# Queries of the second attention block by seven half-block products for eight, spread over the quarters

## The chip, the cores and the metric

The program runs on one core of a Trainium2 chip. The metric is the device time of one execution in microseconds. All inputs and outputs lie in the chip's main memory (HBM); on-chip data lies in SBUF (128 partitions), and matrix products are summed in eight PSUM banks of 128 x 512 fp32 numbers. The engines that work here are TensorE (PE in the profile), VectorE (DVE), ScalarE (ACT), GpSimd (POOL) and SyncE (SP, which here only starts DMA transfers). Each engine runs its own list of instructions in order; they wait for one another on counting semaphores.

## The reference, cut to what matters

One decoder layer on 8 x 128 tokens of 512 numbers: a self-attention block (convolution, 16 heads of 64, projection), then a cross-attention block with 32 heads of 128 numbers, then a routed low-rank network. The change touches the cross-attention:

```python
x = _rmsnorm(hidden_states, ln_weight)              # of the layer-normed rows
h_q = (x @ w_q.T).reshape(b, lq, H, DH)             # H = 32, DH = 128, D = 512
h_k = (key_value_states @ w_k.T).reshape(b, lk, H, DH)
h_v = (key_value_states @ w_v.T).reshape(b, lk, H, DH)
score = jnp.einsum('bqhd,bkhd->bhqk', h_q, h_k) + position_bias[None]
score = jnp.where(m, score, -jnp.inf)
score = jnp.where(m, jax.nn.softmax(score, axis=-1), 0.0)
attn = jnp.einsum('bhqk,bkhd->bqhd', score, h_v).reshape(b, lq, H * DH)
out = attn @ w_out.T
return hidden_states + out
```

## The kernel before, in words

**Numbers in two parts.** Large products are made from operands split into a high half (a copy rounded to the matrix format fp32r) and a remainder (the number minus its high half). A product of two such operands is three matmuls, `three` (L1402 to L1404): high by high, remainder by high, high by remainder. So each weight that is used needs a high half and a remainder in SBUF.

**Stages.** The self-attention runs up to about 172 us of the trace. Then the keys of all 32 heads are made for all tokens, by `keys_of`: the matrices are cut in two by two blocks, two heads at a time, and the four result tiles come from seven half-size products `A11, A12, S2, S3, A22, S1, S4` instead of eight; the sums between weights are made on GpSimd, the sums between results on VectorE. Key tiles (128 x 512 numbers, one head and four of the eight batches) are written to HBM and read back later. This stage ends at about 350 us.

**The quarters.** After it come 64 steps, called quarters here and `quarter` in the code, numbered c = 8 g + q with eight groups g of four heads each; a quarter is one head for four batches. On TensorE a quarter of the loop is, in this order: the scores (L1646, 4 matmuls in plain fp32), the products of probabilities and values of the quarter before (L1664, `values_out`), the query tile of the next quarter (`queries`, 12 matmuls, read out of bank J0 by ScalarE into `qt`), a value tile for the next group (`xvalues`, 12 matmuls into bank J1), and the output projection of the quarter before (12 matmuls into four banks). VectorE takes the row maxima (L1219), divides by the row sums (L1229, L1231, L1234), turns 32 x 32 blocks (L1255, L1261), makes the remainder of the head's output (`low_half`, L1248), which the output projection waits for, and adds finished outputs to `acc` (L1274) in the first and the fifth quarter of a group. ScalarE takes exponentials (L814), the high half of the head's output (L819), copies the query tile (L823), moves 12 turned blocks (L847) and copies the value tile (L852). GpSimd adds mask and position bias for the next quarter (L457).

**Weights.** A group needs four value, four query and four output weight tiles; SyncE loads them through a ring of four slots, and VectorE splits them (`split`: a cast, L1283, then the remainder, L921). Ring slots are freed in order by the count `w_lo` of remainders made.

**The last group.** Group 7 makes no values; its quarter 4 makes column sums of the low-rank weights instead. From quarter 5 on (c = END + 1) the steps are written out one by one and mixed with the first half of the low-rank network.

## Time and profile before

| | |
|---|---|
| device time, three runs | 1007.45 us median (1007.11 to 1007.45) |
| profiled execution, device time | 1007.86 us |
| its span, first to last instruction | 1005.5 us |
| VectorE busy | 677.2 us, 67% |
| ScalarE busy | 598.5 us, 60% |
| GpSimd busy | 252.2 us, 25% |
| TensorE weight loads busy | 827.5 us, 82% |

A share is busy time over the span. TensorE's matmuls overlap, so its busy time does not count work but the time in which at least one matmul was under way. In the rows, "us" after a start is how long an instruction, or several merged ones (x2, x12), took; square brackets give the idle time of the engine just before it and what ended that.

### The profile page before, as it was taken

Reading aid. Unit: us, or ns where it says so; the run is one execution under the profiler, and the core shown is the slowest. Engines: PE = TensorE matmul, PEld = TensorE weight load, DVE = VectorE, ACT = ScalarE, POOL = GpSimd, SP = SyncE. Lnnn points to the kernel's source line nnn. Section 1 sums busy time; section 2 is a strip of 40 time slices with the busy share of each in tenths; the row PEclk is TensorE's granted clock in tenths of the full one; section 3 lists DMA queues with packets and bytes.
Section 4 is the critical chain, followed back from the end, with each engine's and each line's share of the span. In section 5 each row is a group of like instructions: output and inputs, shape, how many; then the busy total and the mean of one; then the engine's idle time right before and its main releaser. Section 6 shows DMA issues by size and latency. Waiting matters only on the chain.

```text
span 1005.5 us, 17422 instructions
## 1 busy us (share of the span) xinstructions
PE 988.3 (98%) x5340; PEld 827.5 (82%) x5340; DVE 677.2 (67%) x2132; ACT 598.5 (60%) x1926; POOL 252.2 (25%) x271
## 2 busy tenths in 40 slices
...
DMA packets 52594, 84.17 MB, mean 84 GB/s; under 512 B 7232, under 2 KB 14400, under 8 KB 52544
## 3 DMA queue, kind: packets, MB, share of 16 engines
...
q8 instruction: 26, 0.43, 0.2%
...
## 4 chain that ended last, share of the span: by engine, by line
PE 78%; POOL 1%; DMA 1%; ACT 1%; issue 1%; DVE 1%; POOLq 0%; ACTq 0%; DVEq 0%; SPq 0%
PE bank L1402 22%; PE bank L1403 22%; PE bank L1404 22%; PE bank L1646 5%; PE bank L1664 5%; PE bank L1729 1%; PE bank L1745 1%; ACT pt L847 0%; PE bank L1410 0%; DMA ring<-in_ctx_t 0%; DMA keys<-kt_b 0%; DMA kt_b<-keys 0%; PE bank L1762 0%; PE bank L1721 0%; PE bank L1750 0%
## 5 line engine op out<-in xcount | busy, mean ns | idle before, releaser
L847 ACT COPY pt<-blocks 32x128 f32<-32x128 f32 x720 | 213.6, 297 | 15.3 <-DVE blocks L1255 6.3
L457 POOL TENSOR_TENSOR bm<-maskb,pb 128x512 f32<-128x512 bf16 x64 | 75.3, 1177 | 549.1 <-DVE nmx L1219 549.1
L814 ACT ACTIVATE sc<-sc,nmx 128x128 f32<-128x128 f32 x256 | 99.8, 391 | 114.0 <-DVE nmx L1219 114.0
L1219 DVE CUSTOM_DVE_ANT_0 sc<-bank,bm 128x128 f32<-128x128 f32 x256 | 58.9, 286 | 79.1 <-issue 77.8
L1402 PE MATMUL bank<-r_x,r_a 128*128 128x512 f32 x256 | 105.1, 411 | 0.0
L1402 PE MATMUL bank<-r_q,r_o 128*128 128x512 f32 x256 | 100.4, 392 | 0.5 <-DVE r_o L1248 0.5
L1402 PE MATMUL bank<-r_q,r_c 128*128 128x512 f32 x256 | 99.9, 390 | 0.9 <-POOL r_q L485 0.9
L1403 PE MATMUL bank<-r_x,r_a 128*128 128x512 f32 x256 | 99.9, 390 | 0.0
L1404 PE MATMUL bank<-r_x,r_a 128*128 128x512 f32 x256 | 99.9, 390 | 0.0
L1404 PE MATMUL bank<-r_q,r_o 128*128 128x512 f32 x256 | 99.7, 389 | 0.0
L1403 PE MATMUL bank<-r_q,r_c 128*128 128x512 f32 x256 | 99.6, 389 | 0.0
L1403 PE MATMUL bank<-r_q,r_o 128*128 128x512 f32 x256 | 99.6, 389 | 0.0
L1404 PE MATMUL bank<-r_q,r_c 128*128 128x512 f32 x256 | 99.6, 389 | 0.0
L1261 DVE STREAM_TRANSPOSE pt<-sc 32x128 f32<-32x128 f32 x240 | 71.3, 297 | 2.5
L823 ACT COPY qt<-bank 128x512 f32<-128x512 f32 x63 | 37.0, 587 | 57.8 <-PE bank L1404 57.8
L1664 PE MATMUL bank<-pt,vals 128*128 128x128 f32 x480 | 63.5, 275 | 0.5 <-ACT pt L847 0.5
L711 ACT ACTIVATE sc<-sc,nmx 128x128 f32<-128x128 f32 x128 | 49.9, 392 | 19.9 <-DVE nmx L1081 19.9
L756 ACT ACTIVATE r_a<-sraw 128x256 fp32r<-128x256 f32 x64 | 26.6, 417 | 56.6 <-PE bank L1404 46.4
L1664 PEld LDWEIGHTS bank<-pt,vals 128*128 128x128 f32 x480 | 58.5, 192 | 0.8 <-ACT pt L847 0.7
L1402 PEld LDWEIGHTS bank<-r_q,r_o 128*128 128x128 f32 x256 | 48.0, 188 | 11.5 <-DVE r_o L1248 1.5
L1402 PEld LDWEIGHTS bank<-r_q,r_c 128*128 128x128 f32 x256 | 48.0, 188 | 11.4 <-POOL r_q L485 1.4
L1404 PEld LDWEIGHTS bank<-r_x,r_a 128*128 128x128 f32 x256 | 48.0, 188 | 10.2
...
## 6 DMA issues: line engine op xcount, KB each, us to landing
...
```

What stands on the lines that cost most here:

```text
L457: nc.gpsimd.tensor_tensor(bm[:, q % 2, :, :], maskb[:, HB * n:HB * n + HB, :], pb[:, h, :].unsqueeze(1).broadcast_to((P, HB, P)), ALU.add)\
L711: nc.scalar.activation(t, t, ACT.Exp, scale=-1.0, bias=nmx[:, i % 2, k:k + 1], accum_out=sums[:, i % 2, k:k + 1]).then_inc(s_exp, 1)
L814: nc.scalar.activation(t, t, ACT.Exp, scale=-1.0, bias=nmx[:, 0, b:b + 1], accum_out=sums[:, 0, b:b + 1]).then_inc(xs_exp, 1)
L823: nc.scalar.copy(qt[:], J0[:, :]).then_inc(xq_sb, 1)
L847: ins = nc.scalar.copy(pt_b[j * SQ:(j + 1) * SQ, :, i * SQ:(i + 1) * SQ], turned_in[i * SQ:(i + 1) * SQ, j, :, :])
L1219: nc.vector.tensor_tensor_reduce(scb[:, b, :], SX[:, b * P:(b + 1) * P], bm[:, q % 2, b, :], -1.0, BIG, ALU.add, ALU.min, nmx[:, 0, b:b + ...
L1261: ins = nc.vector.transpose(pt_b[t, :, t], scb[t, :, t])
L1402: nc.tensor.matmul(dst, a(0), w(0), start=first, stop=False)
L1403: nc.tensor.matmul(dst, a(1), w(0), start=False, stop=False)
L1404: return nc.tensor.matmul(dst, a(0), w(1), start=False, stop=last)
L1646: ins = nc.tensor.matmul(SX[:, t], qt[:, t], ks[q % 2][:, t], start=True, stop=True)
L1664: ins = nc.tensor.matmul(TX[:, t], vals[:, np_, b, hp * P:(hp + 1) * P], pt[:, 0, t], start=True, stop=True)
```

## The change

The keys' scheme is used for the queries too. The query tiles of the first four heads are made whole, ahead of the quarters; those of the other 28 heads come from 14 steps of seven half-size products. One step covers four quarters: quarter 1 and 5 of a group hold the products A11 and A12, 2 and 6 hold S2 and S3, 3 and 7 hold A22 and S1, 4 and 8 hold S4 alone. The first product stands between the scores and `values_out`, the second between `xvalues` and the output projection. All use bank J0. Result tiles are written to HBM (`queries`) and read back two quarters ahead of use. Query weights no longer pass through the ring; they go to a tile `qw` of their own. The small tiles of the low-rank network's weights are loaded near the end instead of at the start.

GpSimd makes the sums between query weights (`query_sums`, four operations of 128 x 256, in quarters 4 and 8), three of the four sums between token blocks (`token_sums`, 14 operations of 128 x 512, once, after the keys) and the remainders of the value weights (`value_weights`, four of 128 x 512, in quarter 4), of which VectorE still makes the high halves. At the end of the self-attention some splitting of value weights moves from ScalarE and GpSimd to VectorE, and the last half-block of probabilities is normed on VectorE instead of GpSimd. The loop over groups covers 1 to 5 instead of 1 to 6, and group 6 is written out.

```diff
+Q_STEP = [("A11", "A12"), ("S2", "S3"), ("A22", "S1"), ("S4", None)]
+Q_SLOT = {"A11": 0, "A12": 1, "S2": 2, "S3": 3, "A22": 0, "S1": 1, "S4": 2}
+Q_OLD = {"A11": ("A22", 1), "A12": ("S1", 1), "S2": ("S4", 1), "S3": ("S3", 1), "A22": ("A11", 0), "S1": ("A12", 0),
+         "S4": ("S2", 0)}
+Q_TAKEN = {"A12": "c1", "S2": "C11", "S3": "u2", "A22": "u3", "S1": "C21", "S4": "u4"}
+QP = XH // 2 - 2
...
+def step(g, q):
+    return 2 * g + (q - 1) // GROUP, Q_STEP[(q - 1) % GROUP]
...
+            def first_store(d):
+                sp.wait_ge(xq_sb, d + 1)
+                sp.dma_start(ques[d], hb[d % 3]).then_inc(xq_st[d % 3], 16)
+            for d in range(2, 8):
+                first_store(d)
...
+                    sp.wait_ge(q_st[m], 32 * g + 16 * ahead)
+                sp.dma_start(qts[(q + 1) % 2][:, :], tile_at(ques, 8 * g + q + 1))\
...
+            def query_store(m, r, p):
+                sp.wait_ge(q_dv, 7 * r + KEY_SUMS[m])
+                sp.dma_start(tile_at(ques, p + GROUP * (int(m[2]) - 1) + int(m[1]) - 1), q_out[m]).then_inc(q_st[m], 16)
...
-                    .then_inc(s_odd, 1)
+                if i < ITEMS - 1:
+                    pool.wait_ge(s_rcp, 2 * i + 2)
+                    t = sc[:, i % 2, 1, :, :]
...
                         .then_inc(w_lo, 1)
-                if i >= ITEMS - 2:
-                    for h in range(2 * (i - ITEMS + 2), 2 * (i - ITEMS + 2) + 2):
...
+            def query_sums(r):
+                first = isinstance(r, int) and r == 0
+                for u in range(2):
...
+                if not first:
+                    pool.wait_ge(qw_lo, 7 * (r - 1) + KEY_HALF["S4"] + 1)
+                nc.gpsimd.tensor_tensor(q_raw("S4"), q_raw("A12"), q_raw("S2"), ALU.subtract).then_inc(qs_raw, 1)
...
+                if kt:
+                    pool.wait_ge(tx_lo, 1)
+                put(t1, x_part(0, 1, kt, 0), x_part(0, 0, kt, 0), ALU.subtract)
+                pool.wait_ge(tx_raw_rdy, n + 1)
+                put(t1, t1, x_part(0, 1, kt, 1), ALU.add)
+                pool.wait_ge(tx_raw_rdy, n + 2)
+                put(t1, t1, x_part(0, 0, kt, 1), ALU.subtract)
+                pool.wait_ge(tx_raw_rdy, n + 3)
+                if kt:
...
+            pool.wait_ge(k_dv, joined("C12", KP - 1))
+            token_sums(0)
+            query_sums(0)
+            token_sums(1)
+            def value_weights(g):
+                for h in range(GROUP):
+                    pos = LOOPED + h
+                    pool.wait_ge(w_hi, PER_LOOP * g + pos + 1)
+                    nc.gpsimd.tensor_tensor(w_r["v"][:, 1, h, :], ring[:, slot_of(pos), :],
+                                            w_r["v"][:, 0, h, :].bitcast(F32), ALU.subtract).then_inc(w_lo, 1)
 
             def group(g, last):
                 for q in range(1, 9):
...
+                    if q == GROUP and not last:
+                        query_sums(2 * g + 1)
+                    if q == 8 and not last and not (isinstance(g, int) and g == GROUPS - 2):
+                        query_sums(2 * g + 2)
...
+            def first_queries(d):
...
+                act.wait_ge(xq_mm, d + 1)
...
+                    if d > 4:
+                        act.wait_ge(xq_st[d % 3], 16)
+                    dst = hb[d % 3]
+                nc.scalar.copy(dst, bank[d % 2][:, :]).then_inc(xq_sb, 1)
...
+            def token_hi(m, kt, raw, n):
...
+                nc.scalar.activation(tx[m][:, 0, kt, :], tx_raw[m], ACT.Copy).then_inc(tx_hi, 1)
+            def query_hi(name, r):
+                if name[0] == "S":
+                    act.wait_ge(qs_raw, 4 * r + int(name[1]))
+                else:
+                    u = int(name == "A22")
+                    act.wait_ge(qw_ld[u], 16 * r + 16)
...
+            def query_first(r):
+                act.wait_ge(q_mm, 7 * r + 1)
+                if isinstance(r, int) and r == 0:
+                    act.wait_ge(xq_st[0], 32)
+                else:
+                    act.wait_ge(q_st["C12"], 16 * r)
+                nc.scalar.copy(q_x, J0[:, :]).then_inc(q_c1, 1)
...
+            def quarter(g, q, back, tail=False):
+                c = 8 * g + q
+                making = not (isinstance(g, int) and g == GROUPS - 1)
+                if not (isinstance(c, int) and c == 0):
+                    probabilities(c)
+                if making and q and step(g, q)[1][0] == "A11":
+                    query_first(step(g, q)[0])
                 if back:
                     head_hi_out(c - 1)
-                if isinstance(c, int) and c == 1:
-                    first_quarters_split(*FIRST_SPLITS[c])
-                queries(c + 1)
+                if making:
+                    r, names = next_halves(g, q)
+                    for name in names:
...
+            first_quarters_split(9, 10)
+            first_queries(2)
+            first_quarters_split(10, 12)
+            token_hi("T1", 0, tx_raw_rdy, 3)
+            first_queries(3)
+            token_hi("T2", 0, tx_raw_rdy, 5)
+            probabilities(0)
+            first_queries(4)
+            token_hi("T4", 0, tx_raw_rdy, 7)
+            first_queries(5)
+            moves(0)
+            token_hi("T1", 1, tx_raw_rdy, 10)
+            first_queries(6)
+            token_hi("T2", 1, tx_raw_rdy, 12)
+            first_queries(7)
+            token_hi("T4", 1, tx_raw_rdy, 14)
             quarter(0, 0, False)
...
+            def token_lo(m, kt, n):
+                dve.wait_ge(tx_hi, n)
+                nc.vector.tensor_tensor(tx[m][:, 1, kt, :], tx_raw[m], tx[m][:, 0, kt, :].bitcast(F32), ALU.subtract)\
+                    .then_inc(tx_lo, 1)
+            def third_sum(kt):
+                t = tx_raw["T3"]
+                if kt:
+                    dve.wait_ge(tx_lo, 7)
+                nc.vector.tensor_tensor(t, x_part(1, 1, kt, 0), x_part(0, 1, kt, 0), ALU.subtract).then_inc(t3_raw, 1)
...
+            def query_lo(name, r):
+                if name == "A22":
+                    dve.wait_ge(qs_raw, 4 * r + 4)
+                dve.wait_ge(qw_hi, 7 * r + KEY_HALF[name] + 1)
+                nc.vector.tensor_tensor(q_w[:, Q_SLOT[name], 1, :], q_raw(name), q_w[:, Q_SLOT[name], 0, :].bitcast(F32),
+                                        ALU.subtract).then_inc(qw_lo, 1)
...
+                elif name == "S2":
+                    put("u2", q_x, q_x)
+                elif name == "S3":
+                    if first:
+                        dve.wait_ge(xq_st[1], 32)
+                    else:
+                        dve.wait_ge(q_st["C22"], 16 * r)
+                    put("u3", q_y, q_x, "u2")
+                elif name == "A22":
+                    dve.wait_ge(q_st["C11"], 16 * r + 16)
+                    put("C21", q_z, q_y, "u3")
+                elif name == "S1":
+                    put("C22", q_y, q_y)
+                    put("u4", q_x, q_x)
...
-                        low_half(c)
-                    if isinstance(c, int) and c == 2:
-                        group_rest(*FIRST_SPLITS[c])
...
+            def quarter_end(g, q):
+                if isinstance(g, int) and g == GROUPS - 1:
+                    return
+                r, names = next_halves(g, q)
+                for name in names:
+                    if name:
+                        query_lo(name, r)
+                if q and step(g, q)[1][1]:
+                    query_sum(step(g, q)[1][1], step(g, q)[0])
 
...
-                    quarter(c, q, True, True, adds)
+                    quarter(g, q, True, True, adds)
+                    if isinstance(c, int) and c == 1:
+                        third_sum(1)
+                        token_lo("T3", 1, 8)
+                    quarter_end(g, q)
...
+            token_lo("T4", 0, 3)
+            third_sum(0)
+            token_lo("T1", 1, 4)
+            token_lo("T2", 1, 5)
+            token_lo("T4", 1, 6)
+            quarter_end(0, 0)
+            token_lo("T3", 0, 7)
...
+            def query_product(name, r):
+                pe.wait_ge(qw_lo, 7 * r + KEY_HALF[name] + 1)
+                if name == "A11":
+                    if not isinstance(r, int) or r:
+                        pe.wait_ge(q_dv, 7 * r)
+                elif name == "A12":
+                    pe.wait_ge(q_c1, r + 1)
+                else:
+                    pe.wait_ge(q_dv, 7 * r + KEY_SUMS[Q_TAKEN[name]])
...
+                if isinstance(r, int) and r == 0 and isinstance(src, str):
...
-                first = isinstance(c, int) and c < 2
-                if back and not first:
-                    values_out()
-                if n_next == 0:
-                    pe.wait_ge(w_lo, PER_GROUP * g + G0 + PER_GROUP * ((q + 1) // 8) + SLOT["q"][h_next] + 1)
-                if first:
-                    pe.wait_ge(k_dv, joined("u3", KP - 1))
-                queries(J0, h_next, n_next)
-                if back and first:
+                if not (isinstance(c, int) and c == 0):
+                    scores(g, q)
+                if making:
+                    query_product(step(g, q)[1][0], step(g, q)[0])
+                if back:
...
-                    if q == GROUP:
-                        pe.wait_ge(w_lo, at + PER_GROUP + GROUP)
-                    xvalues(J1[:, :], HB * (1 - n) + q % GROUP)
+                    xvalues(J1[:, :], HB * (1 - n) + q % GROUP, LOOPED + PER_LOOP * g if q == GROUP else None)
                 else:
                     column_sums()
+                if making and step(g, q)[1][1]:
+                    query_product(step(g, q)[1][1], step(g, q)[0])
...
+                    if isinstance(c, int) and c == 1:
+                        pe.wait_ge(xq_sb, 8)
                     if q <= GROUP:
-                        pe.wait_ge(w_lo, at + SLOT["o"][hp] + 1)
+                        pe.wait_ge(w_lo, G0 + SLOT["o"][hp] + 1 if isinstance(g, int) and g == 0
+                                   else LOOPED + PER_LOOP * (g - 1) + GROUP + hp + 1)
...
 
+            for d in range(1, 8):
+                first_queries(d)
+                if d == 2:
+                    scores(0, 0)
```

GpSimd's list around quarter 4 of group 0, before (rows L457 are the bias and mask of the next quarter):

```order
L457 TENSOR_TENSOR bm<-maskb,pb 128x512 [waits pb_ld3,xs_max]
L457 TENSOR_TENSOR bm<-maskb,pb 128x512 [waits pb_ld0,xs_max]
L457 TENSOR_TENSOR bm<-maskb,pb 128x512 [waits pb_ld1,xs_max]
L457 TENSOR_TENSOR bm<-maskb,pb 128x512 [waits pb_ld2,xs_max]
L457 TENSOR_TENSOR bm<-maskb,pb 128x512 [waits pb_ld3,xs_max]
```

The same place now; L561 is that same bias and mask, L758 the value remainders, L696 to L703 the weight sums:

```order
L561 TENSOR_TENSOR bm<-maskb,pb 128x512 [waits pb_ld0,xs_max]
L758 TENSOR_TENSOR r_q<-ring,r_q 128x512 [waits w_hi] x4
L561 TENSOR_TENSOR bm<-maskb,pb 128x512 [waits pb_ld1,xs_max]
L696 TENSOR_TENSOR sraw<-qw 128x256 [waits qw_lo,qw_ld1,qw_ld0]
L698 TENSOR_TENSOR sraw<-sraw,qw 128x256 [waits qs_raw]
L699 TENSOR_TENSOR sraw<-qw 128x256
L703 TENSOR_TENSOR sraw<-qw,sraw 128x256 [waits qw_lo,qs_raw]
L561 TENSOR_TENSOR bm<-maskb,pb 128x512 [waits pb_ld2,xs_max]
```

Four remainders stand ahead of the bias of quarter 5, and four sums behind it, where nothing stood.

VectorE's list at the end of quarter 3 of group 0, before, from the norming on (L1234) to the maxima of quarter 4 (L1217):

```order
L1234 TENSOR_TENSOR sc<-sc,rinv 128x512 [waits xs_rcp]
L1255 STREAM_TRANSPOSE blocks<-sc 128x512 [waits xs_norm]
L1248 TENSOR_TENSOR r_o<-bank,r_o 128x512 [waits xo_hi]
L1261 STREAM_TRANSPOSE pt<-sc 32x4x32 x4
L1283 CAST r_q<-ring 128x512 [waits w_ld1,xv_mm]
L921 TENSOR_TENSOR r_q<-ring,r_q 128x512 [waits w_hi]
L1283 CAST r_q<-ring 128x512 [waits w_ld2]
L921 TENSOR_TENSOR r_q<-ring,r_q 128x512 [waits w_hi]
L1283 CAST r_q<-ring 128x512 [waits w_ld3]
L921 TENSOR_TENSOR r_q<-ring,r_q 128x512 [waits w_hi]
L1283 CAST r_q<-ring 128x512 [waits w_ld0]
L921 TENSOR_TENSOR r_q<-ring,r_q 128x512 [waits w_hi]
```

And now, where L1481 is a remainder of a query weight half and L1489 a sum of query results out of bank J0:

```order
L1558 TENSOR_TENSOR r_o<-bank,r_o 128x512 [waits xo_hi]
L1582 STREAM_TRANSPOSE pt<-sc 32x4x32 x4
L1481 TENSOR_TENSOR r_a<-sraw,r_a 128x256 [waits qw_hi]
L1489 TENSOR_TENSOR sc<-sc,bank 128x512 [waits q_mm]
L1489 TENSOR_TENSOR sc<-sc,bank 128x512
L1606 CAST r_q<-ring 128x512 [waits w_ld1,xv_mm]
L1606 CAST r_q<-ring 128x512 [waits w_ld2]
L1606 CAST r_q<-ring 128x512 [waits w_ld3]
L1606 CAST r_q<-ring 128x512 [waits w_ld0]
L1531 MEMSET scratch 128x1 [waits xp_own,bm_rdy,xs_mm]
```

The four remainders have left VectorE's list, and a remainder and two sums have come ahead of the casts.

ScalarE's list between the keys and the first full quarter, before (L808 is the copy of the first query tile, L852 of a value tile, L814 exponentials):

```order
L618 ACTIVATE r_q<-ring 128x512 [waits w_ld0,k_mm]
L808 COPY qt<-bank 128x512 [waits xq_mm]
L814 ACTIVATE sc,sums<-sc,nmx 128x128 [waits xs_max] x4
L823 COPY qt<-bank 128x512 [waits xq_mm]
L847 COPY pt<-blocks 32x4x32 [waits k_st_C21,xb_rdy,k_dv,k_mm]
L847 COPY pt<-blocks 32x4x32 x11
L852 COPY vals<-bank 128x512 [waits xv_mm]
```

Now the end of that stretch, from the moved blocks of quarter 0 on; L987 copies a whole query tile, L998 makes the high half of a token sum from `tx_raw`, L1012 that of a query weight half:

```order
L1046 COPY pt<-blocks 32x4x32 x11
L998 ACTIVATE r_a<-vals 128x512 [waits k_mm,tx_raw_rdy]
L987 COPY sc<-bank 128x512 [waits xq_st0,xq_mm]
L998 ACTIVATE t<-vals 128x512 [waits k_mm,tx_raw_rdy]
L987 COPY sc<-bank 128x512 [waits xq_st1,xq_mm]
L998 ACTIVATE r_a<-vals 128x512 [waits k_mm,tx_raw_rdy]
L1012 ACTIVATE r_a<-qw 128x256 [waits xq_mm,qw_ld0] x2
L1071 COPY vals<-bank 128x512 [waits tx_lo,xv_mm]
```

The weight halves of the first half-size products (L1012) stand behind the last of the token sums.

## Rows read from the trace of the kernel before

**Rows 1.** Page, busy time: engine, us, share, matmuls.
```profile
PE 988.3 (98%) x5340; PEld 827.5 (82%) x5340; DVE 677.2 (67%) x2132; ACT 598.5 (60%) x1926; POOL 252.2 (25%) x271
```

**Rows 2.** Waits of TensorE from 430 us on: total, times, longest.
```profile
PE bank L1402 <- DVE r_o L1248: 0.5, 1, 0.5
```

**Rows 3.** Timeline, TensorE, one quarter: start, us.
```profile
646.58 1.05 PE L1646 MATMUL bank<-kt,qt 128*128 128x128 f32 x8
...
647.47 1.06 PE L1664 MATMUL bank<-pt,vals 128*128 128x128 f32 x8
648.28 0.48 PE L1402 MATMUL bank<-r_x,r_a 128*128 128x512 f32 x1
...
656.54 1.05 PE L1646 MATMUL bank<-kt_b,qt 128*128 128x128 f32 x8
```

**Rows 4.** Timeline, TensorE, quarters 0 to 2.
```profile
349.72 1.05 PE L1646 MATMUL bank<-kt,qt 128*128 128x128 f32 x8
350.53 0.48 PE L1402 MATMUL bank<-r_x,r_a 128*128 128x512 f32 x1
...
360.31 1.05 PE L1664 MATMUL bank<-pt,vals 128*128 128x128 f32 x8
361.12 0.48 PE L1402 MATMUL bank<-r_q,r_c 128*128 128x512 f32 x1
...
377.66 1.05 PE L1646 MATMUL bank<-kt_b,qt 128*128 128x128 f32 x8
```

**Rows 5.** Timeline, VectorE, GpSimd and ScalarE, the quarter of rows 3.
```profile
649.90 0.16 DVE L1231 TENSOR_TENSOR rinv<-rinv,anyv 128x4 f32<-128x4 f32 x1
650.10 0.69 DVE L1234 TENSOR_TENSOR sc<-sc,rinv 128x512 f32<-128x512 f32 x1
...
651.46 0.65 DVE L1248 TENSOR_TENSOR r_o<-bank,r_o 128x512 fp32r<-128x512 f32 x1
...
653.30 0.43 DVE L1283 CAST r_q<-ring 128x512 fp32r<-128x512 f32 x1
...
648.78 1.17 POOL L457 TENSOR_TENSOR bm<-maskb,pb 128x512 f32<-128x512 bf16 x1 [8.57 <-DVE nmx L1219]
...
651.91 3.69 ACT L847 COPY pt<-blocks 32x128 f32<-32x128 f32 x12
```

**Rows 6.** Timeline, GpSimd and VectorE, two overlaps; then GpSimd's casts, ns min/median/max.
```profile
203.96 0.74 POOL L516 TENSOR_TENSOR sraw<-ring 128x256 f32<-128x256 f32 x1 [1.99 <-DVE r_a L1127]
204.31 0.67 DVE L1127 TENSOR_TENSOR r_a<-sraw,r_a 128x256 fp32r<-128x256 f32 x1
...
183.97 1.74 POOL L503 TENSOR_TENSOR vals<-ring 128x512 f32<-128x512 f32 x1
184.48 1.78 DVE L1122 TENSOR_TENSOR t<-kt,t 128x512 fp32r<-128x512 f32 x1
...
L423 POOL CAST r_a<-ring x8: 609/612/2704, 16.7 to 33.1; 128x512 fp32r<-128x512 f32 x8
```

**Rows 7.** Timeline, GpSimd and TensorE, end of the self-attention.
```profile
171.62 2.50 POOL L485 TENSOR_TENSOR r_q<-ring,r_q 128x512 fp32r<-128x512 f32 x2
...
174.17 0.50 PE L1402 MATMUL bank<-r_q,r_c 128*128 128x512 f32 x1 [0.94 <-POOL r_q L485]
...
192.31 0.47 PE L1402 MATMUL bank<-r_c,r_a 128*128 128x512 f32 x1 [0.92 <-ACT vals L683]
```

**Rows 8.** Timeline, VectorE and TensorE, quarters 4 to 6 of the last group.
```profile
949.61 0.68 DVE L1248 TENSOR_TENSOR r_o<-bank,r_o 128x512 fp32r<-128x512 f32 x1
...
953.57 0.60 PE L1750 MATMUL bank<-ident,sc 128*128 128x128 f32 x4
...
960.14 0.50 PE L1402 MATMUL bank<-r_q,r_o 128*128 128x512 f32 x1 [0.54 <-DVE r_o L1248]
...
963.90 0.60 PE L1750 MATMUL bank<-ident,sc 128*128 128x128 f32 x4
...
975.30 0.60 PE L1750 MATMUL bank<-ident,sc 128*128 128x128 f32 x4
```

370 lines of the change are left out of this document (270 added, 100 removed).

## The prediction

> **What bounds the kernel now.** I read the busy table first. TensorE is busy 98% of the span, the next engine 67% [rows 1]. A busy share can hide waits, so the waits of TensorE came next: from 430 us on it waited once for 0.5 us [rows 2] (and once for 0.2). So each matmul removed there is time saved, as long as nothing else becomes late. Then the timeline of one quarter [rows 3]: it begins at 646.58, the products with the values at 647.47, 36 fp32r matmuls follow from 648.28, and the next quarter begins at 656.54. That is a period of 9.96 with scores of 0.89, values 0.81, and 8.26 for 36 matmuls: 0.09 for the first and 0.2267 for each, so a tile of 12 is 2.72. Last, what other engines do in that quarter [rows 5], as times after its start: VectorE's small product with the mask at 3.32, the norming at 3.52, the end of `low_half` at 651.46 + 0.65, or 5.53. TensorE's output projection needs that one.
>
> **Fewer matmuls.** Before, 56 tiles of seven groups cost 12 matmuls each; now 14 steps cost 42 for four tiles instead of 48. That is 14 x 6 = 84 fewer, x 0.2267 = **-19.05**. A half-size product now stands between scores and values. In quarters 0 and 1 of before that is so already: scores 349.72 to 350.53 are 0.81, values 360.31 to 361.12 are 0.81 [rows 4], not more than in the contiguous form. The split costs nothing. All savings lie in quarters 4 and 8 (30 matmuls). There the output projection starts at 0.81 + 1.45 + 0.81 + 2.81 = 5.88, only 0.35 after `low_half` ends. This margin covers the saving, and is watched below.
>
> **Six tiles moved.** Eight whole tiles are made ahead of the quarters, where two were made by then (the first, and one in quarter 0). The queries of group 7 no longer stand in group 7. So 6 x 12 = 72 matmuls more come at the front (**+16.3**) and 72 fewer at the end. Do they all come off there? Without its query tile a quarter of group 7 reaches the outputs at 0.89 + 0.81 + 2.81 = 4.5, but `low_half` ends at 5.53. So the outputs of the second and third quarter start at about 5.6, and the period is 5.6 + 2.81 = 8.4 (-1.55 each); in the first, where additions stand ahead on VectorE, I take 5.95 and 8.75 (-1.2). In the fourth, which began at 953.57 - 9.96 = 943.61, `low_half` ended at 950.29 [rows 8], so 6.7 + 2.8: -0.45. The fifth waited for `r_o` already at 960.14 [rows 8]: -0.1. The sixth (963.90 to 975.30) is 11.4 long with much other work: its full 2.75. Sum **-7.6**; bounds -4 (if each of these quarters finds VectorE 0.6 later) and -12 (if their chains pull forward as maxima start earlier).
>
> **End of the self-attention.** TensorE waits 0.94 for a remainder by GpSimd, two of which took 2.50, and 0.92 for a high half [rows 7]. The remainders go to VectorE, where one takes 0.55 (186.26, its end, less 185.71, the end of GpSimd's operation; rows 6). I take all but a trace of both waits away: **-2.0**, with 0.1 for what follows; bounds -2.5 and 0.
>
> **The front.** From 349.72 to 377.66 are 27.94 [rows 4]; the work in it is 0.81 + 24 matmuls, and two full quarters, 26.26. So 1.67 was lost, and goes with the rebuilt start. New waits, each with its list:
> - The seventh whole tile waits for ScalarE's copy, behind 12 moved blocks (3.69 for 12, rows 5) against 2.72 of TensorE for a tile: 1.0.
> - The first product A11, in quarter 1, needs weight halves that ScalarE makes behind the last token sum. TensorE is there after 7 tiles, one value tile and twice the scores: 349.72 + 19.7 + 2.8 + 1.6 = 373.8, and 374.3 with part of the wait above. GpSimd starts about 1 us after the keys, at 350.75, when VectorE has its last sum (0.65). It has 14 sums, taken at 1.25 as its remainders [rows 7], and four at 0.74 [rows 6]: 20.5. The sums depend on one another, so I allow 0.1 between two: 373.0. Seven VectorE operations with two SBUF inputs fall into that stretch and can hold it for 0.55 each (below): 376.9. Then three high halves on ScalarE, at 0.4 as VectorE's cast [rows 5], and a remainder of 0.28: 378.3. Against 374.3 that is 4.0, which I take, since VectorE's seven stand just there; without the seven it is 0.2, at most 5.5.
> - S2, in quarter 2, waits for the result sum of quarter 1, which now stands behind three sums and a remainder for `T3` on VectorE, 4 x 0.55, and behind its own remainders: 2.6; bounds 0 and 4.
> Sum 7.6 - 1.7 = **+5.9**; bounds 0 and +9. The stores and loads of query tiles have two quarters, some 20 us.
>
> **GpSimd against VectorE.** This decides. In two places of the trace both work on SBUF operands. At 203.96 GpSimd runs a sum for 0.74, to 204.70; VectorE's remainder, started at 204.31, ends at 204.98, 0.28 later. At 183.97 GpSimd runs 1.74, to 185.71; VectorE's, from 184.48, ends at 186.26 [rows 6]. A VectorE operation with two SBUF inputs thus waited for the GpSimd sum to end and then ran 0.28 (256 numbers) or 0.55 (512). The other way round, eight casts of GpSimd took 0.61 in the median, but one took 2.70 [rows 6].
>
> Before, GpSimd did nothing in a quarter but the bias, 1.17 at 648.78, done before the norming at 650.10 [rows 5]. Now quarter 4 has four remainders. Each waits for a cast; the casts start on VectorE at about 8.7 of quarter 3 (653.30 - 646.58 = 6.7, plus a remainder and two sums out of the bank: 0.28 + 2 x 0.65, plus the delay of the later bank), and four last 1.7 [rows 5]. The maxima come next on VectorE, and read a bank. GpSimd's four at 1.25 fill from about 10.1 of quarter 3 to 5.1 of quarter 4 without a gap, and the maxima allow the product with the mask at 3.3 of it. It waits for the third remainder to end, at 3.9. The norming waits for the fourth, at 5.1, and ends at 5.65 in place of 4.2. All behind moves by 1.45: `low_half` ends at 6.98, the outputs start at 7.04 instead of 5.89. TensorE loses 1.15 in each of seven groups: **+8.05**. From both sides: nothing, if GpSimd is early (the margin of 0.35 covers a shift of less than that), and 3.2 a group, if the fourth remainder ends 2 us later. I take the middle one because all its terms are rows. In quarter 8 the four weight sums (4 x 0.74) stand behind the bias, which ends at 3.4 at the earliest: they meet the same two operations with pieces of 0.74 instead of 1.25, so 0.15 to 0.9; I take 0.5 x 6 = **+3.0**.
>
> The Trainium skill (SBUF — State Buffer, "SBUF: two separate sides") says that the port pair shared by the two engines is an exclusive lock, that an operation of VectorE with two SBUF inputs takes it, and that whoever starts first holds it for the whole instruction. The two overlaps agree. By that page a copy or cast in a two-port mode takes the lock as well, which is the third rival below.
>
> **VectorE's load.** A group removes 4 query casts (0.43), 4 query and 4 value remainders (0.55), 6.1 in all, and adds 14 remainders of 0.27 and 14 sums out of a bank (0.65): 12.9. That is 0.85 more a quarter on 6.7 of 9.96. Hidden on average; the fullest quarter, the first with its additions, comes near 9.7. ScalarE loses 8 query copies and gains 14 short halves and two copies: nothing.
>
> **Sum.** -19.05 + 16.3 - 7.6 - 2.0 + 5.9 + 8.05 + 3.0 = +4.6. On the profiled execution's 1007.86 that gives 1012.5; the median of the runs stands 0.4 below it, so **1012.0**.
>
> **Rivals.**
> 1. *The remainders miss the softmax.* GpSimd runs them between VectorE's reads, or they end before 3.9, and the margin in quarters 4 and 8 covers the rest. Then +11.05 goes: 1001.4 less 0.4, 1001.0; with front waits at +3.5 it is 998.6. For it: the norming needs only that the fourth remainder ends at 3.7 instead of 5.1; GpSimd would have to start 1.4 us earlier. Against it: the casts need the ring and stand behind two sums. This is the case in which the kernel is faster: it decides from a stall under 0.3 a quarter.
> 2. *A stretch of half that.* The stall in quarter 4 is 0.6 and that in quarter 8 is 0.2: 4.2 + 1.2 in place of 11.05, 1006.4, no change.
> 3. *Casts and remainders take turns.* If a cast is held by a running remainder and holds the next, each of four pairs takes 1.7 in line, the casts end some 3 us late and so do the maxima behind them: 3.3 x 7 = 23 in place of 8.05, about 1027; with half of it 1019.5. For it: the cast of 2.70. Against it: that was GpSimd's own cast.
> 4. *VectorE's fullest quarter runs over.* If the first quarter of each group loses 2 us to waits for weight sums and halves, some 1.4 is hidden, and 0.6 to 2 x 14 steps at most are not: 1020 to 1030.
> 5. *The change does less than it says* (a saved product only becomes a wait): the outputs of quarters 4 and 8 would start where they did, at 7.2: +19 in place of 11.05, 1020. It needs `low_half` 1.3 late in both.
>
> **Chances.** The forecast 0.50, its own range 1006.5 to 1017; rival 1, 0.28; of rivals 3, 4 and 5, 0.11, 0.06 and 0.05 (rival 2 is the forecast's low end, 0.10 of its 0.50, and another 0.02 of it lies below). About 0.2% (2 us) is what a measurement of this kernel can tell from no change. Faster: 0.28 + 0.02 = 0.30. Same: 0.10. Slower: 0.38 + 0.22 = 0.60. The range goes from rival 1 without most of its low front case to rival 3 at half: 999.5 to 1019.5.
>
> **What would show it.** Right: TensorE's waits from 430 us on name `r_o` with about 1.1 in quarters 4 and 0.5 in quarters 8; in quarter 4 VectorE's norming ends with GpSimd's fourth remainder plus 0.55; quarters without either last 9.96; the first two of the last group about 8.4 to 8.8; A11's first product waits some 4 us for a weight half. Wrong: remainders that end before 3.7 of the quarter (rival 1), casts over 1 us (rival 3), maxima waiting on VectorE itself in quarter 1 (rival 4).

## The result, and the profile after

The changed kernel takes 1021.77 us (median of four runs, 1020.48 to 1022.58) against 1007.28 us (four runs, 1006.60 to 1007.45). The ratio is 1.0144, with a 95% interval from 1.0132 to 1.0156. It is slower, as forecast, but by 14.5 us where 4.6 were forecast, and outside the range.

The page's first row, which answers to [rows 1], and TensorE's waits from 430 us to the end (line waited at, releaser, total us, times, longest), which answer to [rows 2]:

```profile
PE 977.7 (96%) x5256; PEld 815.7 (80%) x5256; DVE 778.9 (76%) x2262; ACT 610.0 (60%) x1989; POOL 355.9 (35%) x366
...
PE bank L1729 <- DVE r_o L1558: 18.9, 11, 2.5
```

The 84 matmuls are gone (5340 to 5256) and TensorE is busy 10.6 us less, yet the span is 1019.6 us instead of 1005.5. VectorE works 102 us more, GpSimd 104 us more. TensorE, which had waited 0.5 us for `r_o`, waits for it eleven times. Where the waits stand, in the timeline of TensorE (start, us; L2009 are scores, which begin a quarter): quarter 4 and the start of quarter 5 of a group, and a quarter 8 and the start after it.

```profile
654.97 0.47 PE L1729 MATMUL bank<-r_q,r_o 128*128 128x512 f32 x1 [1.79 <-DVE r_o L1558]
...
657.80 1.05 PE L2009 MATMUL bank<-kt_b,pt 128*128 128x128 f32 x8
...
608.59 1.05 PE L2009 MATMUL bank<-kt,qt 128*128 128x128 f32 x8
...
617.21 1.05 PE L2009 MATMUL bank<-kt_b,pt 128*128 128x128 f32 x8
```

Quarter 8 takes 617.21 - 608.59 = 8.62, the full saving. Quarter 4 began at 647.12 and takes 10.68, so it loses 2.07 against a quarter 8. All seven quarters 4 take 10.68. The other quarters take 9.97. (The idle time in the row is 1.79, some 0.28 less than the loss, as the end of the last matmul ahead of the wait still counts as busy.)

The difference of the two profiled spans, stretch by stretch, from the starts of the scores in both traces (us, after less before):

| stretch | forecast | measured |
|---|---|---|
| up to the start of quarter 3 of the first group: six tiles more, end of self-attention, front waits | +16.3 - 2.0 + 5.9 = +20.2 | +22.1 |
| from there to the last group, quarter 1: 84 matmuls fewer | -19.05 | -19.0 |
| the same, quarters 4 | +8.05 | +14.5 |
| the same, quarters 8 | +3.0 | 0 |
| the same, period 9.97 for 9.96 | 0 | +0.7 |
| last group, quarter 1 to the end | -7.6 | -4.2 |
| sum | +4.6 | +14.1 |

The front (350 to 400 us): TensorE's two long waits there, and the granted clock behind the second (window, its length, busy us of PE, PEld, DVE, ACT and POOL, then the clock as a share of full speed, DMA share and GB/s).

```profile
364.42 0.50 PE L1729 MATMUL bank<-r_x,r_a 128*128 128x512 f32 x1 [2.50 <-ACT sc L987]
...
377.64 0.79 PE L1729 MATMUL bank<-r_x,r_a 128*128 128x512 f32 x1 [3.86 <-DVE r_a L1481]
...
376.00:378.00 2.00, 0.36 (x1) 0.36 (x2) 1.92 (x4) 0.66 (x2) 0.10 (x1) 0.55 0.91 293
378.00:380.00 2.00, 2.00 (x6) 1.52 (x6) 1.51 (x10) 1.02 (x4) 0.00 (x0) 0.50 0.94 353
...
382.00:384.00 2.00, 2.00 (x9) 1.63 (x8) 1.95 (x5) 1.65 (x5) 0.00 (x0) 0.74 0.02 4
```

The clock fell to half speed (1.2 GHz) at 376.2, within the wait of 3.86, and stayed there up to 383.0, for 5.4 us of matmuls: one of 0.39 took 0.79. Quarter 1 took 16.64 instead of 9.97, that is 3.86 of waiting and 2.8 of slow matmuls. None of the forecast's terms held such a cost.

**Quarter 4, the place that decides.** The timeline of VectorE and GpSimd, which answers to [rows 5] (the quarter begins at 647.12):

```profile
645.81 3.61 DVE L1606 CAST r_q<-ring 128x512 fp32r<-128x512 f32 x4
649.35 0.28 DVE L1533 CUSTOM_DVE_ANT_0 sc<-bank,bm 128x128 f32<-128x128 f32 x1
...
651.56 0.28 DVE L1543 TENSOR_TENSOR rinv<-rinv,anyv 128x4 f32<-128x4 f32 x1
651.87 1.62 DVE L1546 TENSOR_TENSOR sc<-sc,rinv 128x512 f32<-128x512 f32 x1
...
654.16 0.65 DVE L1558 TENSOR_TENSOR r_o<-bank,r_o 128x512 fp32r<-128x512 f32 x1
...
646.31 5.51 POOL L758 TENSOR_TENSOR r_q<-ring,r_q 128x512 fp32r<-128x512 f32 x4 [15.86 <-DVE r_q L1606]
651.78 1.17 POOL L561 TENSOR_TENSOR bm<-maskb,pb 128x512 f32<-128x512 bf16 x1
```

Four casts that the forecast put at 1.7 (and that take 1.43 in experiment 1, without GpSimd beside them) take 3.61 while GpSimd's remainders run between them. The maxima start 2.23 into the quarter instead of 1.1. Then the norming (L1546) takes 1.62 instead of 0.69: it started at 651.87, when GpSimd's bias had just begun at 651.78, and it ended at 653.49, that is 0.54 after the bias ended at 652.95. The small product ahead of it in VectorE's list (L1543) had begun at 651.56, was held by the fourth remainder, which ended at 651.82, and was through at 651.84. So when the bias began, the norming was not yet waiting; it came 0.09 us too late. `low_half` ends 7.69 into the quarter, where the forecast had 6.98 and the kernel before 5.53.

### The profile page after: what moved, and what is told of

It is laid out like the page before. It is cut to its first block, busy times and chain, and to the rows that moved or that the text cites. A ratio compares the mean times of both kernels' runs of the same rounds, so it can differ in the third digit from the quotient of the medians.

```text
span 1019.6 us, 18143 instructions
## 1 busy us (share of the span) xinstructions
PE 977.7 (96%) x5256; PEld 815.7 (80%) x5256; DVE 778.9 (76%) x2262; ACT 610.0 (60%) x1989; POOL 355.9 (35%) x366
## 4 chain that ended last, share of the span: by engine, by line
PE 80%; DVE 10%; issue 4%; ACT 2%; DMA 2%; POOL 1%; SPq 0%; DVEq 0%; ACTq 0%; POOLq 0%
PE bank L1729 22%; PE bank L1730 21%; PE bank L1731 21%; PE bank L2009 4%; PE bank L2026 4%; PE bank L1825 2%; ACT sc L1026 2%; DVE r_q L1606 2%; DVE sc L1546 2%; PE bank L1864 1%; PE bank L1834 1%; PE bank L2097 1%; DVE r_o L1558 1%; PE bank L2113 1%; DMA sc<-in_conv_w 1%
## 5 line engine op out<-in xcount | busy, mean ns | idle before, releaser
L561 POOL TENSOR_TENSOR bm<-maskb,pb 128x512 f32<-128x512 bf16 x64 | 76.5, 1195 | 319.8 <-DVE nmx L1533 319.8
L1729 PE MATMUL bank<-r_q,r_c 128*128 128x512 f32 x256 | 105.1, 411 | 0.0
L1730 PE MATMUL bank<-r_q,r_c 128*128 128x512 f32 x256 | 100.2, 391 | 0.0
L1731 PE MATMUL bank<-r_q,r_c 128*128 128x512 f32 x256 | 99.9, 390 | 0.0
L1489 DVE TENSOR_TENSOR sc<-sc,bank 128x512 f32<-128x512 f32 x98 | 65.9, 684 | 19.3 <-PE bank L1731 19.3
L758 POOL TENSOR_TENSOR r_q<-ring,r_q 128x512 fp32r<-128x512 f32 x28 | 38.6, 1410 | 111.4 <-DVE r_q L1606 111.4
L1729 PEld LDWEIGHTS bank<-r_q,r_o 128*128 128x128 f32 x256 | 48.3, 189 | 35.3 <-issue 22.2
L2026 PEld LDWEIGHTS bank<-pt,vals 128*128 128x128 f32 x480 | 63.3, 193 | 4.5
L1731 PEld LDWEIGHTS bank<-r_q,r_o 128*128 128x128 f32 x256 | 48.3, 189 | 10.2
L1731 PEld LDWEIGHTS bank<-r_q,r_c 128*128 128x128 f32 x256 | 48.2, 188 | 10.2
L1730 PEld LDWEIGHTS bank<-r_q,r_o 128*128 128x128 f32 x256 | 48.4, 189 | 9.6
L1729 PEld LDWEIGHTS bank<-r_q,r_c 128*128 128x128 f32 x256 | 48.5, 190 | 8.3 <-issue 0.2
```

The lines of the kernel that those rows point to most:

```text
L561: nc.gpsimd.tensor_tensor(bm[:, q % 2, :, :], maskb[:, HB * n:HB * n + HB, :], pb[:, h, :].unsqueeze(1).broadcast_to((P, HB, P)), ALU.add)\
L1489: nc.vector.tensor_tensor(dst, a, J0[:, :], ALU.add).then_inc(q_dv, 1)
L1729: nc.tensor.matmul(dst, a(0), w(0), start=first, stop=False)
L1730: nc.tensor.matmul(dst, a(1), w(0), start=False, stop=False)
L1731: return nc.tensor.matmul(dst, a(0), w(1), start=False, stop=last)
L2026: ins = nc.tensor.matmul(TX[:, t], vals[:, np_, b, hp * P:(hp + 1) * P], pt[:, 0, t], start=True, stop=True)
```

## The experiments

**1. Remainders only after all casts** (theory A against B).

```diff
-                    pool.wait_ge(w_hi, PER_LOOP * g + pos + 1)
+                    pool.wait_ge(w_hi, PER_LOOP * g + LOOPED + GROUP)
```

> Edit: GpSimd starts the four value remainders of a group only when VectorE has made all four high halves. Theory A (a cast of VectorE out of SBUF and a running GpSimd remainder take turns, so the four casts last 3.6 us instead of 1.7 and the row maxima of quarter 4 start 2.2 us into the quarter instead of 1.1): the casts are back at 1.7 us, the maxima at 1.1, but the remainders now end at about 5.6 of the quarter and hold the norming, so quarter 4 still loses about 2 us and the time stays within 3 us of 1021.8. Rival B (VectorE is simply full there, because two sums and a remainder of the queries stand ahead of the casts): casts and maxima stay where they are, 3.6 and 2.2.

Measured: 1018.15 us (one run). VectorE and GpSimd in the same quarter, which began at 646.92:

```profile
645.61 1.43 DVE L1606 CAST r_q<-ring 128x512 fp32r<-128x512 f32 x4
648.02 0.29 DVE L1533 CUSTOM_DVE_ANT_0 sc<-bank,bm 128x128 f32<-128x128 f32 x1 [0.99 <-issue]
...
650.95 1.74 DVE L1546 TENSOR_TENSOR sc<-sc,rinv 128x512 f32<-128x512 f32 x1
...
647.11 5.03 POOL L758 TENSOR_TENSOR r_q<-ring,r_q 128x512 fp32r<-128x512 f32 x4 [16.86 <-DVE r_q L1606]
652.09 1.61 POOL L561 TENSOR_TENSOR bm<-maskb,pb 128x512 f32<-128x512 bf16 x1
```

The casts are back at 1.43 and the maxima at 1.10, so casts and remainders do take turns, and B falls: VectorE had 0.99 us to spare ahead of the maxima. But the remainders now hold the norming instead (1.74, ending 0.55 after the fourth remainder). Here it had begun well before that remainder ended at 652.14, and it went ahead of the bias, which took 1.61 instead of 1.17. The quarter still loses 10.07 - 8.61 = 1.46, less than the "about 2" that A said, and the time fell by 3.6 us, where A had said 3 at most.

**2. Casts on ScalarE, remainders still on GpSimd** (theory A against C).

```diff
+            def value_casts(g, first):
+                act.wait_ge(xv_mm, 8 * g + 8)
+                for h in range(first, GROUP):
+                    pos = LOOPED + h
+                    act.wait_ge(w_hi, PER_LOOP * g + pos)
...
+                    nc.scalar.activation(w_r["v"][:, 0, h, :], ring[:, slot_of(pos), :], ACT.Copy).then_inc(w_hi, 1)
...
+                    if q == 3 and making:
+                        value_casts(g, 0)
```

> Edit: the four high halves of the value weights are made by ScalarE behind its moved blocks of quarter 3, the remainders stay on GpSimd. Theory A: the maxima start at 1.1 of quarter 4, the remainders end at about 4.5, hold the norming by 0.5 to 1.5, and quarter 4 loses 0.5 to 1.5 instead of 2.07: time 1011 to 1018. Rival C (what costs is only the last remainder and the bias behind it, wherever the casts are made): the loss stays near 2, time 1020 to 1022.

Measured: 1022.01 us (one run). ScalarE's casts, VectorE's norming and GpSimd (quarter 4 began at 646.61):

```profile
645.44 2.70 ACT L1056 ACTIVATE r_q<-ring 128x512 fp32r<-128x512 f32 x4
...
651.22 1.62 DVE L1556 TENSOR_TENSOR sc<-sc,rinv 128x512 f32<-128x512 f32 x1
...
646.15 5.02 POOL L758 TENSOR_TENSOR r_q<-ring,r_q 128x512 fp32r<-128x512 f32 x4 [16.22 <-ACT r_q L1056]
651.11 1.19 POOL L561 TENSOR_TENSOR bm<-maskb,pb 128x512 f32<-128x512 bf16 x1
```

The maxima start at 1.09, as A said, but the loss is 1.93. That is C; A's 0.5 to 1.5 and its time were missed. The casts' turn-taking can be taken away whole and almost nothing comes back, because the norming again arrives just behind the bias. Of several things that hold one chain, only the one that ends last counts.

**3. The norming ahead of the bias** (I against J), on the changed kernel as it was:

```diff
+                    if q == GROUP and not last:
+                        pool.wait_ge(xs_norm, c + 1)
                     if not last or q < 7:
                         pool.wait_ge(xs_max, 4 * c)
```

> Edit: GpSimd's bias of quarter 5, which stands right behind the four value remainders, waits until VectorE has normed quarter 4. Theory I (the norming lost its turn to that bias: both wait for the fourth remainder, the bias goes first, and the norming takes 1.62 instead of 0.69): the norming ends about 0.6 after the fourth remainder, and quarter 4 loses 0.9 to 1.3 us instead of 2.07, 5 to 8 us less in seven groups. Rival J (the norming waits for the remainders alone): the loss stays within 0.2 of 2.07.

Measured: 1015.73 us (one run). GpSimd and VectorE, in the quarter that began at 643.93:

```profile
643.12 5.50 POOL L758 TENSOR_TENSOR r_q<-ring,r_q 128x512 fp32r<-128x512 f32 x4 [15.86 <-DVE r_q L1608]
649.59 1.16 POOL L561 TENSOR_TENSOR bm<-maskb,pb 128x512 f32<-128x512 bf16 x1 [0.98 <-DVE sc L1548]
...
648.67 0.69 DVE L1548 TENSOR_TENSOR sc<-sc,rinv 128x512 f32<-128x512 f32 x1
```

The norming is back at 0.69, and quarter 4 takes 9.72 to 9.75 instead of 10.68: 0.95 x 7 = 6.6 of the 14.5 that the quarters 4 lose. That is I. One wait, on an instruction of another engine that nobody is waiting for, is worth nearly half of this loss. What is left, 1.11 to 1.14 a quarter, is what the remainders themselves cost.

**4. No value remainders on GpSimd.** One cast and all four remainders on VectorE, one cast and one remainder of them ahead of the query remainder, three casts on ScalarE:

```diff
-                        dve.wait_ge(xv_mm, c + 4)
-                        for s in range(GROUP):
+                        for s in range(1, GROUP):
                             split("v", s)
...
+                    if q == 3 and not last:
+                        dve.wait_ge(xv_mm, c + 5)
+                        split("v", 0)
                     quarter_end(g, q)
...
-                    if q == GROUP and not last:
-                        value_weights(g)
```

> Edit: no value remainders on GpSimd. VectorE makes one high half and all four remainders of the value weights, ScalarE the other three high halves. Theory A: the loss in quarter 4 is between 0 and 0.4 in place of 2.07, so 11.7 to 14.5 us go: 1007.3 to 1010. Rival B (VectorE's load is what delays quarter 4): its list is longer by four remainders of 0.6 less three casts of 0.43, about 1.1 us, so the loss stays at 2 us or grows, time at or above 1021.

Measured: 1012.69 us (six runs, 1009.74 to 1015.27), ratio 1.0056 (1.0040 to 1.0072) to the kernel before. VectorE ahead of the maxima, and TensorE's wait in that quarter, which began at 642.72:

```profile
642.61 2.10 DVE L1169 TENSOR_TENSOR r_q<-ring,r_q 128x512 fp32r<-128x512 f32 x3
644.63 0.29 DVE L1541 CUSTOM_DVE_ANT_0 sc<-bank,bm 128x128 f32<-128x128 f32 x1
...
649.21 0.47 PE L1738 MATMUL bank<-r_q,r_o 128*128 128x512 f32 x1 [0.44 <-DVE r_o L1566]
```

The loss is 9.33 - 8.61 = 0.72: of 14.5 us 9.4 are back, and the time fell by 9.1. This is less than the 11.7 to 14.5 that A said, and the time lies above A's 1007.3 to 1010, but B, for whom a longer list on VectorE meant no gain, falls clearly. What is left is VectorE's own list: the maxima start at 1.91.

**5. The front: first weight halves earlier** (D against E).

```diff
             first_queries(7)
+            query_hi("A11", 0)
+            query_hi("A12", 0)
             token_hi("T4", 1, tx_raw_rdy, 14)
```

(VectorE's remainders of the same halves moved likewise, ahead of the remainders of the second half of the token sums.)

> Edit: the high halves and remainders of the first two query weight halves stand ahead of the last token sum's on ScalarE and VectorE. Theory D (the first product A11 waited 3.9 us only for its place in the two lists, and that wait let TensorE's clock fall to half for some 6 us, worth 2.8): A11 starts within 1 us of TensorE's arrival, the granted clock stays at 1.00, quarter 1 takes 10 to 12.5 us instead of 16.6, time 1016 to 1018 (some of it comes back as a wait for quarter 1's head output). Rival E (GpSimd's sums set the pace, the wait only moves): quarter 1 and 2 together take as long as before within 1 us, time above 1020.5.

Measured: 1022.56 us. TensorE's waits between 350 and 400 us, first of the changed kernel, then of this one:

```profile
PE bank L1729 <- DVE r_a L1481: 3.9, 1, 3.9
PE bank L1729 <- ACT sc L987: 2.5, 1, 2.5
```

```profile
PE bank L1731 <- ACT sc L987: 2.9, 1, 2.9
PE bank L1731 <- DVE r_a L1483: 2.5, 1, 2.5
PE bank L1731 <- DVE r_o L1560: 0.4, 1, 0.4
```

A11 no longer waits, and quarter 1 takes 11.24 instead of 16.64. But quarter 2 takes 14.30 instead of 10.38 and the stretch ahead of quarter 1 takes 22.47 instead of 20.04 (the clock was at half speed between 366.6 and 370.0 in that stretch, and between 390.5 and 393.9 in quarter 2). From the first scores to quarter 3 are 48.0 us, 1 us more than in the changed kernel. D falls: the wait moved. E's time holds, but not its "within 1 us" for quarters 1 and 2 together, which take 25.5 instead of 27.0; the stretch ahead of them lost more than that.

**6. What sets the front.** Two runs. In one GpSimd's 14 token sums work on 16 of 512 columns (so the queries of groups 1 to 7 come out wrong), in the other they start some 4 us earlier and the lists are mended:

```diff
-                    nc.gpsimd.tensor_tensor(dst, a, b, op).then_inc(tx_raw_rdy, 1)
+                    nc.gpsimd.tensor_tensor(dst[:, 0:16], a[:, 0:16], b[:, 0:16], op).then_inc(tx_raw_rdy, 1)
```

> Left out: GpSimd's 14 token sums work on 16 of 512 columns, so queries of groups 1 to 7 are wrong. Theory E: TensorE's waits between the first scores and quarter 3 fall from 6.5 us to under 2.5, the clock stays up, and that stretch takes 38 to 41 us in place of 47.1. Rival F (order on ScalarE and VectorE): the waits stay over 4 us.

Measured: 1018.61 us (one run); from the first scores to quarter 3 40.9 us instead of 47.1, and the clock stays up there. (Only some 3 of these 6 us reach the time: in this execution the clock fell to half at 571 and at 960 us, where it had stayed up in the trace of the changed kernel.) TensorE's waits in it:

```profile
PE bank L1729 <- DVE r_a L1481: 2.0, 1, 2.0
PE bank L1729 <- ACT sc L987: 1.1, 1, 1.1
```

So the sums, with what they hold on VectorE and with the slow clock that their waits brought, cost 6.2 of the 9.7 us that the stretch has above its 37.4 of work. The waits fall to 3.1, between E's 2.5 and F's 4: a part is the lists' own.

```diff
-            pool.wait_ge(k_dv, joined("C12", KP - 1))
+            pool.wait_ge(k_dv, joined("u4", KP - 1))
             token_sums(0)
-            query_sums(0)
             token_sums(1)
+            query_sums(0)
...
+            first_queries(4)
             probabilities(0)
-            first_queries(4)
```

> Edits, all at the front: GpSimd's token sums may start when the key sum u4 is made (some 4 us earlier), the query weight sums stand behind all token sums, ScalarE copies the fifth whole tile ahead of quarter 0's exponentials, and the first weight halves stand ahead of the last token sum's. Theory E (GpSimd's 14 sums and what they hold on VectorE set the pace of the front): from the first scores to quarter 3 takes 40 to 42 us in place of 47.1 (work alone is 37.4), time 1015 to 1017. Rival F (VectorE's and ScalarE's own lists set the pace): over 45 us, time above 1019.5.

Measured: 1019.29 us, ratio 1.0120 (1.0104 to 1.0135), and 44.8 us to quarter 3. It lies between the two forecasts, of 40 to 42 and of over 45. The start of the sums and the order of the lists were changed together here, so this run does not tell what each of them gave. With the edits of experiment 4:

> The edits of e3_split and e5_front_early together. If the two losses are apart from one another, their gains add: 1012.7 less what e5_front_early gains (5 by theory E), so 1006 to 1009. If the front's waits come from elsewhere, 1011 to 1013.

Measured: 1012.21 us, ratio 1.0043 (1.0029 to 1.0057), the second of the two cases. The two gains did not add: in its profiled execution the front took 46.7 us, with a wait of 2.48 in quarter 2 and the clock at half speed behind it. Part of what one wait gave was lost to the next.

**7. The tail: matmuls without use as cover** (G against H).

```diff
+            for _ in range(6):
+                for kt in range(KT):
+                    nc.tensor.transpose(TURN[1][:, kt * P:(kt + 1) * P], acc[:, 1, kt * P:(kt + 1) * P], ident[:])
             adapter_turn(1)
             head_out(END, 0)
```

> Edit: 24 transposes whose results are overwritten stand in quarter 5 of the last group, just ahead of the second turned block of acc, where TensorE waited 2.55 for r_o and its clock fell to half. Theory G (query products that stood there before only covered that wait, and kept the clock up): the added work costs nothing, the wait falls to under 0.5, the granted clock stays at 1.00 between 970 and 980 and that quarter is 0.5 to 1.2 us shorter. Rival H (the matmuls that left were a gain): the quarter grows by 2 us or more.

First TensorE in the last group of the changed kernel (its first, fourth and fifth quarter), with the clock at the last of the three; then the same place with the 24 transposes:

```profile
939.75 0.47 PE L1729 MATMUL bank<-r_q,r_o 128*128 128x512 f32 x1 [1.33 <-DVE r_o L1558]
...
964.71 0.47 PE L1729 MATMUL bank<-r_q,r_o 128*128 128x512 f32 x1 [2.18 <-DVE r_o L1558]
...
973.90 0.79 PE L1729 MATMUL bank<-r_q,r_o 128*128 128x512 f32 x1 [2.55 <-DVE r_o L1558]
...
974.00:976.00 2.00, 2.00 (x5) 1.61 (x6) 2.00 (x4) 0.00 (x0) 0.00 (x0) 0.50 0.00 0
```

```profile
972.95 0.50 PE L1729 MATMUL bank<-r_q,r_o 128*128 128x512 f32 x1
...
974.00:976.00 2.00, 2.00 (x15) 1.69 (x13) 1.90 (x9) 0.59 (x1) 0.00 (x0) 1.00 0.00 0
```

With more work the quarter is shorter: 10.14 us instead of 11.52, and the whole took 1017.53 (one run). No wait is left there and the clock stays at full speed. That is G, with more than the 0.5 to 1.2 it said. The output projection starts at the same place of the quarter in both, 5.9 us after its start, as it waits for VectorE; the 1.4 us are what the clock had cost behind it. The query tile that left this quarter had been cover.

**8. What the runs point to, together.** Three steps, each mended where the one before still waited. The first, in its main lines (GpSimd, TensorE in quarter 4 of the last group, ScalarE in quarter 3 of a group; the edits of experiments 5, 6 and 7 as above):

```diff
+            third_sum(0)
...
-                    if q == GROUP and not last:
-                        value_weights(g)
...
+                    if after_bias:
+                        third_sum(1)
...
+                    if tail:
+                        pe.wait_ge(q_dv, 7 * QP)
+                        for _ in range(18):
+                            nc.tensor.transpose(J0[:, 0:P], ident[:], ident[:])
                     pe.wait_ge(xo_lo, c)
...
+                    if q == 3 and making:
+                        value_casts(g, 0)
```

> What the runs point to, together: value high halves on ScalarE and their remainders on VectorE; the third token sum on GpSimd too, all sums 4 us earlier, output weights' splits of the front behind quarter 1; 18 and 24 transposes without use as cover for the waits for r_o in quarters 4 and 5 of the last group. If the front is set by the lists' order (43 us to quarter 3 instead of 47), quarter 4 of a group by VectorE's 0.43 (loss 0.3 instead of 0.72) and the tail by the clock, the sum is 1012.7 - 4 - 3 - 2 = 1003.7; 1002 to 1007. If GpSimd's third sums hold VectorE in quarter 1, the front gives nothing: 1007 to 1009.

Measured: 1011.56 us, ratio 1.0037 (1.0023 to 1.0051), above both forecasts, 1002 to 1007 and 1007 to 1009. Quarter 1 takes 10.28, but quarter 2 takes 17.59: `T3`'s first high half stood behind ScalarE's 12 moved blocks. Quarter 4 of a group loses 1.4, where 0.3 was expected, since VectorE waited 1.03 us for the first of ScalarE's casts. The second step takes the split of experiment 4 for it, and moves that high half:

```diff
+                        if isinstance(c, int) and c == 1:
+                            token_hi("T3", 0, t3_raw, 3)
                         moves(c)
```

> e10_best with two differences: value weights split as in e3_split (one high half on VectorE ahead of the query remainder, three on ScalarE; all remainders on VectorE), and the high half of the first part of T3 ahead of ScalarE's moved blocks of quarter 1 instead of behind. In e10 that high half came 3.7 us late and quarter 2 took 17.6 us. If the lists' order is what the front waits for, quarter 2 takes 10 to 12, quarter 3 begins 38 to 40 us after the first scores, quarter 4 of a group loses 0.7 instead of 1.4: 1011.6 - 6 - 5, so 1000 to 1003. If contention with GpSimd's third sums sets quarter 2, it stays over 14 and the time over 1004.

Measured: 1006.90 us (1003.87 to 1007.82), ratio 0.9994 (0.9985 to 1.0003): no difference from the kernel before. One wait of 3.77 us is left, in quarter 2. The one execution in which the granted clock was 1.00 throughout took 1003.87; all others had 0.996 to 0.998. The expected 1000 to 1003 was missed, and quarter 2 with 14.56 stayed on the rival's side. Two output weights' remainders stood ahead of quarter 2's maxima on VectorE, which started 5.2 us into the quarter. They waited for ScalarE's high halves, and took 2.77 for two while GpSimd ran a sum for `T3` and a bias:

```profile
382.77 2.77 DVE L1190 TENSOR_TENSOR r_q<-ring,r_q 128x512 fp32r<-128x512 f32 x2 [1.26 <-ACT r_q L802]
385.48 0.28 DVE L1551 CUSTOM_DVE_ANT_0 sc<-bank,bm 128x128 f32<-128x128 f32 x1
```

The third step moves them, and ScalarE's high halves for them, ahead of quarter 1:

```diff
-                    if isinstance(c, int) and c == 1:
-                        group_rest(10, 12)
...
             token_lo("T1", 1, 4)
+            group_rest(10, 12)
             token_lo("T2", 1, 5)
```

> e11_best2, with the last two output weights of the front split before quarter 1 instead of behind it (they held the maxima of quarter 2 back by 4 us there), and quarter 0's exponentials again ahead of the copy of the fifth whole tile. If the 3.8 us wait of product S3 in quarter 2 came from those late maxima: quarter 2 takes 10 to 11.5 us instead of 14.6, no wait over 2 us is left in the front, the granted clock is 1.00 in nearly all runs, and the median is 1000 to 1003, faster than the kernel before by 0.4 to 0.7%. If T3's chain over GpSimd, ScalarE and VectorE is what is late: the wait stays over 2.5 us and the median within 1 us of e11's 1006.9.

Measured: 1001.54 us (five runs, 1001.38 to 1001.90) against 1006.86: ratio 0.9948, interval 0.9934 to 0.9961. **This version is faster than both kernels.** TensorE's waits in its whole span:

```profile
PE bank L1747 <- DVE r_o L1577: 6.5, 10, 1.3
...
PE bank L1747 <- DVE r_a L1491: 1.4, 1, 1.4
```

No wait over 2 us is left from 350 us on, the granted clock is 1.00 (0.999 in one of the runs), and the five runs lie within 0.5 us of each other. Those of the changed kernel lay within 2.1. Quarter 2's maxima now start 1.2 us into it. It takes 12.25 us instead of 14.56; the 10 to 11.5 that was expected was missed, as a wait of 1.4 for a remainder is left in it. So the late maxima were 2.4 us of the wait of 3.8, not all of it.

## Why the prediction was wrong, step by step

The side was right, and so was what the reasoning called the decisive place, but the size was not: +4.6 forecast, +14.1 in the profiled spans. By its own terms:

- **Fewer matmuls (-19.05).** Right: -19.0, and every quarter 8 shows it. The period of all quarters grew by some 0.015 us, 0.7 in all. That bounds what the split of scores and values costs; whether it is the split was not looked into.
- **GpSimd against VectorE, quarter 4 (+8.05; measured +14.5).** The term that failed most. The step "the norming waits for the fourth [remainder], at 5.1, and ends at 5.65" looked at GpSimd's four remainders as if nothing came behind them. The fourth ended at 4.70 of the quarter, 0.4 earlier than forecast. But the bias of quarter 5 stood behind it in the same list and had long been free to start, and the norming, which stood behind a small product that the remainder held, came 0.09 us after it (experiment 3: 6.6 us). With the bias kept back the loss is 1.11 to 1.14, close to the 1.15 of the sum. The step also took the maxima to start at 1.1; they started at 2.23, because casts take turns with the remainders. I had kept that for rival 3, at a chance of 0.11, on the strength that the one overlong cast in [rows 6] was GpSimd's own. Experiment 1 shows it for VectorE's. By itself it is worth little (experiment 2: 0.14 a quarter), as the norming would be held anyway. Measured 10.68 - 8.61 = 2.07 where 1.15 stood; the bounds of 0 to 3.2 held it.
- **The same, quarter 8 (+3.0; measured 0).** A place read wrongly. GpSimd's list is a quarter ahead: what stands as "quarter 8" runs as soon as the maxima of quarter 7 are done. The four sums ran from 601.85 on in the quarter that began at 598.62. It has 36 matmuls, so its output projection starts 1.36 us later than in a quarter 8 and has the slack to cover them: it took 9.97. The order was read from the list; the time at which a row of it runs has to be read from its wait. The first sums and the norming of that quarter 7:

```profile
601.85 0.73 POOL L696 TENSOR_TENSOR sraw<-qw 128x256 f32<-128x256 f32 x1
602.66 1.27 POOL L698 TENSOR_TENSOR sraw<-sraw,qw 128x256 f32<-128x256 f32 x1
...
602.63 0.69 DVE L1546 TENSOR_TENSOR sc<-sc,rinv 128x512 f32<-128x512 f32 x1
```

- **The front (+5.9; measured +8.3, which is 22.1 - 16.3 + 2.5).** The three waits were named, their sizes were not: 2.5 for the seventh tile (1.0 forecast), 3.9 for A11 (4.0), 0.2 for S2 (2.6). Their sum, 6.6 against 7.6, was even too high. What was left out is the clock: 2.8 us lost at half speed behind the wait of 3.86. Every wait was summed as if it cost its own length.
- **The tail (-7.6; measured -4.2).** The first three quarters came out at 8.82, 8.49 and 8.61 where 8.75, 8.4 and 8.4 were forecast. The fourth gave 0.32 (0.45), but from a length of 8.63 in the kernel before: I had its start at 943.61, taking a full period off [rows 8], where it was 945.38. The sixth gave 2.67 (2.75). The fifth was forecast at -0.1 and came out at +1.2: with its cover gone TensorE waited 2.55, and the clock fell to half speed (experiment 7). Behind it the span grew by another 1.5, in the stores of the output: the last stretch, from the last scores to the end, took 31.3 us in this trace and 29.8 in that of the kernel before. In the traces of the twelve experiments it took 29.8 in six and 30.7 to 31.5 in six, with the same instructions there, so it can't be put down to the change. In each of the long ones one of SyncE's last eight starts of a transfer took 1.1 to 1.9 us, where all take 0.33 to 0.35 in the short ones; why stays open.
- **End of the self-attention (-2.0).** Measured about -2.5, within its bounds.

The two clock drops (2.8 and 1.4) and the store (1.5), some 5.7 us together, were in no case of the forecast, and neither was the norming's lost turn. The range ended at 1019.5 because rival 3 was entered there at half of its price.
